# A graph network's near sum in strips of 32 features, and row picking moved ahead of the preceding unit's sum

## What was changed

The one-hot rows and the messages change places in the near sum. The messages, in strips of 32 features, become the stationary operand, each strip in its own quarter of the array's columns, and the four tiles are accumulated in PSUM. The result has features on partitions and nodes along the row, as `agg_t` has, so the copy and the fold go. Apart from that, a sorted unit's `pick_x` now comes ahead of the sum of the preceding unit.

```diff
 # TensorE, scatter of a near unit
                         for t in range(UNIT_TILES):
-                            mm = nc.tensor.matmul(p_near[t * NEAR:(t + 1) * NEAR, 0:P], onehot[a % HOT_BUFS][:, t, :],
-                                                  msg[s][:, t * TILE:(t + 1) * TILE], start=True, stop=True,
-                                                  tile_position=(0, t * NEAR))
+                            for f in range(0, P, STRIP):
+                                mm = nc.tensor.matmul(p_near[f:f + STRIP, 0:NEAR],
+                                                      msg[s][:, t * TILE + f:t * TILE + f + STRIP], onehot[a % HOT_BUFS][:, t, :],
+                                                      start=(t == 0), stop=(t == UNIT_TILES - 1), tile_position=(0, f))
...
-                def fold_parts(m, p, u):
-                    a = near_steps.index(u)
-                    pe.wait_ge(part_copied, count(m, p, near_steps, a))
-                    nc.tensor.matmul(p_near[:, P:P + NEAR], part_sb[a % 2][:, :], fold[:, :], start=True, stop=True
-                                     ).then_inc(folded, 1)
...
                             lin(m, p, u + 2)
-                            if u > 1 and is_near(u - 2):
-                                fold_parts(m, p, u - 2)
                             edge_w(m, p, u)
+                            if is_sorted(u):
+                                pick_x(m, p, u)
                             if u > 0:
                                 scatter(m, p, u - 1)
-                            if is_sorted(u):
-                                pick_x(m, p, u)
 # ScalarE
-                    if u > 2 and is_near(u - 3):
-                        copy_part(m, p, u - 3)
...
-                def copy_part(m, p, u):
-                    a = near_steps.index(u)
-                    act.wait_ge(folded, count(m, p, near_steps, a - 2))
-                    act.wait_ge(scattered, done(m, p, u))
-                    nc.scalar.copy(part_sb[a % 2][:, :], p_near[:, 0:P]).then_inc(part_copied, 1)
 # VectorE, add_near
-                    dve.wait_ge(folded, count(m, p, near_steps, a))
-                    nc.vector.tensor_tensor(now, p_near[:, P:P + NEAR], now, ALU.add).then_inc(near_added, 1)
+                    dve.wait_ge(scattered, done(m, p, u))
+                    nc.vector.tensor_tensor(now, p_near[:, 0:NEAR], now, ALU.add).then_inc(near_added, 1)
```

More of the change, by code:

```diff
@@ L22 @@
 NEAR = 32
+STRIP = 32
 WINDOW = 128
@@ L178, in gnn_resnorm @@
         row_no = kept("row_no", [P, 1])
-        fold = kept("fold", [P, NEAR])
         final_nodes = kept("final_nodes", [1, halves])
@@ L257, in gnn_resnorm @@
         msg = [kept(f"msg{s}", [P, UNIT]) for s in range(2)]
-        part_sb = [kept(f"part_sb{s}", [P, P]) for s in range(2)]
         h_all = xf_parts[0][:, :, :, :].rearrange("p b k f -> p (b k f)").bitcast(F32)
@@ L328, in gnn_resnorm @@
         hot_done = sem("hot_done")
-        part_copied = sem("part_copied")
-        folded = sem("folded")
         near_added = sem("near_added")
@@ L829, in near @@
                                 node_part(m, p, k, part)
-                        if is_near(units - 1):
-                            copy_part(m, p, units - 1)
                         for k, part in tail_parts:
@@ L878, in _ @@
             for raised in (lin_done, abs_done, exp_done, ln_done, ssp_done, w_done, w_biased, msg_done, scattered,
-                           picked, hot_done, part_copied, folded, near_added, win_added):
+                           picked, hot_done, near_added, win_added):
                 dve.sem_inc(raised, FREE)
@@ L897, in _ @@
             stepped(nc.vector.tensor_scalar(earlier[:, :, :], earlier_f[:, :, :], 0.0, None, ALU.is_gt))
[L898 to L902, removed]
             dve.wait_ge(loads, 80)
@@ L1426, in near @@
                             lin(m, p, u + 2)
-                            if u > 1 and is_near(u - 2):
-                                fold_parts(m, p, u - 2)
                             edge_w(m, p, u)
+                            if is_sorted(u):
+                                pick_x(m, p, u)
                             if u > 0:
                                 scatter(m, p, u - 1)
-                            if is_sorted(u):
-                                pick_x(m, p, u)
                             for k, part in node_parts[u]:
                                 node_part(m, p, k, part)
-                        if is_near(units - 2):
-                            fold_parts(m, p, units - 2)
                         scatter(m, p, units - 1)
-                        if is_near(units - 1):
-                            fold_parts(m, p, units - 1)
                         for k, part in tail_parts:
```

## The computation

```python
W = ssp(edge_attr @ mlp_w1[l] + mlp_b1[l]) @ mlp_w2[l] + mlp_b2[l]
W = W * C[:, None]                      # C from the edge length
xf = h @ conv_w1[l]
msg = xf[src] * W
agg = jax.ops.segment_sum(msg, dst, num_segments=N)
x2 = agg @ conv_w2[l] + conv_b2[l]
h = h + (ssp(x2) @ lin_w[l] + lin_b[l])
```

## The kernel as it stood

| | |
|---|---|
| time, median of 3 | 7478.44 us (7477.42 to 7482.5) |
| profiled execution, its time / span | 7478.36 / 7476.5 us |
| busy share of the span: PE, PEld, DVE, ACT, POOL | 92%, 68%, 81%, 60%, 69% |
| mean granted clock of TensorE | 0.927 |

### Its profile

How to read it: one execution, slowest core, us unless ns; L and a number is a source line. 1 busy time by engine, 2 the same in 40 slices (tenths; PEclk the granted TensorE clock), 3 DMA queues, 4 the chain that set the end, 5 groups by cost and what they waited for, 6 DMA issues and landing times. The chain is left out here.

```text
span 7476.5 us, 171086 instructions
## 1 busy us (share of the span) xinstructions
PE 6863.3 (92%) x51017; PEld 5098.6 (68%) x51017; DVE 6067.8 (81%) x12751; ACT 4484.5 (60%) x7960; POOL 5170.5 (69%) x5297
## 2 busy tenths in 40 slices
PE   1666789999999999999999999999999999999997
PEld 1333357777777777677777677777677777777775
DVE  5666568888878888788888788888788888888887
ACT  1222246666666666666666666666666666666665
POOL 2776757777567777577777577777577775777773
PEclk6555589999999999999999999999999999999998
DMA  5777755555555555455555455555455555555554
GB/s 135 212 220 219 226 146 155 153 154 152 142 142 154 155 154 154 132 151 155 153 156 150 132 154 155 154 151 152 131 156 154 154 151 138 146 153 155 154 153 138
DMA packets 907893, 1168.90 MB, mean 156 GB/s; under 512 B 240044, under 2 KB 584864, under 8 KB 903080
## 3 DMA queue, kind: packets, MB, share of 16 engines
q1 hardware_dynamic: 702418, 799.83, 34.5%
q0 software_dynamic: 169216, 340.01, 19.9%
q10 hardware_dynamic: 35350, 17.92, 0.8%
HBM read 997.29 MB, written 162.53 MB: 155 GB/s over the span
## 5 line engine op out<-in xcount | busy, mean ns | idle before, releaser
L723 POOL DMA_INDIRECT xg<-xf_rows,src_all x4392 | 4264.1, 971 | 1755.2 <-issue 1336.3
L1360 PEld LDWEIGHTS p_w<-w_sb,ssp 128*128 128x128 f32 x16176 | 2045.2, 192 | 453.3 <-issue 370.3
L1360 PE MATMUL p_w<-w_sb,ssp 128*128 128x128 f32 x16176 | 2227.6, 281 | 0.0
L1351 PE MATMUL p_lin<-attr_sb,w_sb 101*128 101x512 f32 x4048 | 2170.0, 617 | 56.3 <-DVE ssp L1095 32.5
L787 ACT ACTIVATE x_act<-p_lin 128x512 f32<-128x512 f32 x2024 | 1205.9, 596 | 1624.3 <-PE p_lin L1351 1586.8
L1086 DVE TENSOR_TENSOR w_edge<-p_w,b_all 128x512 f32<-128x512 f32 x2022 | 1378.9, 682 | 136.2 <-PE p_w L1360 110.1
L793 ACT ACTIVATE x_act<-x_act,half_col 128x512 f32<-128x512 f32 x2024 | 1463.3, 723 | 30.8
L1095 DVE SCALAR_TENSOR_TENSOR ssp<-p_lin,x_act 128x512 f32<-128x512 f32 x2023 | 1387.8, 686 | 25.2 <-ACT x_act L793 19.1
L789 ACT ACTIVATE x_act<-x_act 128x512 f32<-128x512 f32 x2024 | 1275.6, 630 | 63.8
L1394 PE MATMUL p_win<-slot_hot,msg 128*128 128x168 f32 x7392 | 1226.3, 309 | 36.2 <-DVE msg L1118 33.9
L1103 DVE TENSOR_SCALAR slot_hot<-node_no,slot_rel,slot_cut 128x168 f32<-128x168 f32 x3696 | 1170.1, 378 | 0.0
(11 more groups left out here) (148 smaller groups left out, 3371.1 us busy)
## 6 DMA issues: line engine op xcount, KB each, us to landing
attr_sb<-attr_t SPq DMA_DIRECT2D x1241, 200.0 KB
attr_sb<-slot_attr SPq DMA_DIRECT2D x927, 200.0 KB
pick<-slot_pick SPq DMA_DIRECT2D x844, 125.0 KB
onehot<-near_hot SPq DMA_DIRECT2D x1102, 64.0 KB
xg<-xf_rows,src_all POOLq DMA_INDIRECT x4392
slot_rows<-zeros SPq DMA_DIRECT2D x28, 1144.0 KB, 8.9
back<-slot_rows SPq DMA_DIRECT2D x154, 208.0 KB, 6.0
slot_attr<-turned SPq DMA_DIRECT2D x154, 200.0 KB
```

Source lines behind the costliest of these rows:

```text
L723: nc.gpsimd.indirect_dma_start(out=xg[g % XG_BUFS][:, t * P:(t + 1) * P], out_offset=None, in_=xf_rows[p], in_offset=bass.IndirectOffsetOn ...
L1351: nc.tensor.matmul(p_lin[s][:, :], w1[w], attr_sb[j][0:lin_rows, :], start=True, stop=True).then_inc(lin_done, 1)
L1360: mm = nc.tensor.matmul(p_w[s][:, cols], ssp[s][:, cols], w2[p], start=True, stop=True)
```

## Expected

TensorE's queue was taken to bound the six layers: 0.1 us saved per near unit, 110 us in all, plus 0 to 20 us from the moved pick, gave 7,370 us, with a range of 7,260 to 7,690 us.

## Measured

New time over old: 0.9944, so faster.

The changed kernel takes 7,436.5 us (median of 5 runs, 7,434.82 to 7,441.13), before 7,478.44 us (5 runs): ratio 0.9944, 95% interval 0.9929 to 0.9958. That is 42 us, where 108 us were forecast. The profiled execution took 7,435.99 us, its span is 7,434.2 us. TensorE's mean granted clock from 1200 to 6200 us was 0.99 in both kernels, so the clock doesn't tell them apart.

A forecast was written before the change was run, and what follows sets the result against it.

The forecast's parts named there:

- TensorE sets the pace: In the six layers TensorE is busy nine tenths and more, so its queue time per near unit, 1,098 times, counts.
- the ScalarE and VectorE chains had room: The removed fold, ScalarE's copy and the step between them were all work that the ScalarE and VectorE chains had room for.
- The gain of the new sum: Near units on TensorE: sum and fold hold the queue 0.55 us, the new sum 0.45 us; saves 110 us in all.
- The move of the pick: Picking a sorted unit's rows ahead of the sum moves no work and removes only waits, which are few; 0 to 20 us.
- The lid by GpSimd's gathers: Gathers waited for free buffers only 51.5 us in 2,100 us, about 150 us over six layers; beyond that gathers begin to bind.
- The strongest way to slower: Strips pass one after another, taking 1.05 us, 0.50 us more per unit; kernel near 8,030 us; slower overall had chance 0.33.
- The pace that was read from the eight loads before: Weight loads start about 7 ns apart, four strips side by side; for 32 pairs, loads and passes each need about 0.25 us.

## Looking back

### Why the prediction had the side right and the size wrong

**The main cause.** The change takes some 175 us from TensorE's queue, and 42 us of it reach the end (7,478.4 to 7,436.5 us), because VectorE's queue, which the change hardly shortens (6,067.8 us busy before, 6,055.2 us after), was close behind. With TensorE faster, TensorE waits for VectorE. An account of the distances between the starts of TensorE's batches, each kind measured against its own undisturbed distance, shows it: 175 us of own work went and 146 us of waiting came. What confirms it is the relief of VectorE. When near and spill units left out the bias of the edge weights, an operation of VectorE, the kernel before took 7,414.2 us and the changed one 7,247.5 us: 167 us between them instead of 42.

**TensorE sets the pace, and "the ScalarE and VectorE chains had room".** This is the step that failed: a saving on TensorE's queue was counted one for one. ScalarE did have room (1,833.0 us of its idle time in the changed kernel is a wait for the linear product), VectorE had little. VectorE is busy 81% of the whole span before and 85% in the layers (4,247.9 of the 5,000 us from 1200 to 6200), but much of the rest isn't room: ahead of each near add VectorE stands idle about 0.3 us (342.8 us for 1,098 adds before, 324.7 us after), and about 0.1 to 0.2 us lie between a bias and the message that needs it. TensorE's waits were already there before the change, 56.3 us ahead of the linear product and 36.2 us ahead of the sorted sum, and ended mostly with VectorE; the change took them to 95.2 and 98.3 us. The forecast took note only that such waits were few.

**The gain of the new sum, 0.10 us a unit, 110 us in all.** The right sign, too small. With the strips alone the queue's own work fell by 197 us, 0.18 us a unit. The sum with its 32 passes was put at 0.45 us and holds the queue 0.39 us; the rest of the difference lies around the fold, which was put at 0.20 us. So TensorE's share was put too low by 0.08 us a unit, and the part that shows at the end too high: one for one, the whole change's 175 us would have shown.

**The move of the pick, 0 to 20 us of gain.** Wrong. Alone it cost 17 us (7,498.7 us against 7,482.1). The order of the batches has a price of its own: with copy and fold in place, the stretch from an edge product over the pick, the near sum and the linear product to the fold took 2.98 us in the new order and 2.94 us in the old, at some 750 places. What a batch costs depends on its neighbours: in the changed kernel the linear product held the queue 0.96 us behind a near sum (4506.40 to 4507.36) and 0.86 us behind a sorted sum (4509.40 to 4510.26). The Trainium skill, page "TensorEngine Tiling (Array Packing)", section Key Properties, says that changing the tiling mode drains TensorE; the 0.10 us here agree with it, though no run here isolates a drain. With the strips in, the move made no difference that the intervals show: 7,433.8 us without it, 7,436.5 us with it.

**The lid by GpSimd's gathers, about 150 us.** Not what bound. With a quarter of the gathers left out GpSimd waited 1,763.5 us for buffers, and the changed kernel gained only some 24 us. And with VectorE relieved the changed kernel ended 235 us below the kernel before (7,247.5 against 7,482.1 us) with all gathers in, more than the lid would have let through. So the time that GpSimd waits for buffers was no measure of the room that was left.

**The strongest way to slower, strips one after another at 1.05 us.** It didn't come. The 32 loads of a unit cover 0.348 us at 112 ns each; end to end they would take 32 x 0.112 = 3.6 us. The pace that was read from the eight loads before, a start every 7 ns, carried over to 32. Four side by side, one in each quarter of the array, isn't all of it: at 112 ns each that would give 32 x 0.112 / 4 = 0.90 us, so loads of the same quarter overlapped too.

The Trainium skill, page "TensorEngine Tiling (Array Packing)", section PSUM Bottleneck, warns that tiling speeds up TensorE but not the copying out of PSUM, which may become the bottleneck. This case agrees in part: VectorE's near add, which reads the sum from PSUM, took 192 ns before and after, and VectorE's queue came to bind, but most of that queue is other work than the near add.

### What to carry to other kernels

Before counting a saving on a nearly full engine one for one, look at who ends its few waits: if another engine does, and that engine's idle gaps are fixed steps of its own queue and not waits for the first one, the saving shows only until the second engine binds. Here a saving of some 175 us gave 42. To test it cheaply, take work off the second engine in both kernels and compare again: 42 us became 167. The order of batches can also cost something by itself, 17 us for the pick alone here, so a move that "moves no work" needs the distances between starts, by neighbours, as its price.

### What the runs showed of the hardware

Thirty-two fp32 weight loads of 128 by 32, spread over the four quarters of the array's columns, started about 7.6 ns apart and covered 0.348 us, although each lasted 112 ns; with their 32 passes of 32 columns they held the queue 0.39 us. In the kernel before, eight loads of 128 by 32 and eight passes of 128 columns held it 0.35 us. So four times as many instructions, with the same multiplications, cost 0.04 us here.
